# Attention and FFN block: inner product with 128-column weights, the eviction of the inner layer moved, one PSUM bank pair reassigned

## The diff under test

The weights of the inner product get 128 columns instead of 64: the host writes them twice side by side, so that the upper 64 partitions of the result repeat the lower ones, and only the lower ones are read. The larger weights are put into the right side of SBUF, which comes free later, so their load (GpSimd's queue, from f32 to bf16) is issued after `pU`, the end of the last product that uses the old contents, and not with the other constants. On VectorE `gev` is put ahead of `scale` in steps 3 to 10 and 12 to 15. The projection of tile 9, the second one in step 11, takes the bank pair of the last K' unit (pair 1) and not pair 2.

```diff
-    slot["o", 9] = 2
+    slot["o", 9] = slot["k", 15]
...
-    w2d_h = din("w2d", [128, 8 * M])
+    w2d_h = din("w2d", [128, 8 * 128])
...
-    w2d = sbl("w2d", [128, 8 * M], BF16)
...
-            g.dma_start(out=w2d[:, :], in_=w2d_h).then_inc(sFfn, 16)
...
         junk = sbr("junk", [128, D], BF16)
+        w2d = sbr("w2d", [128, 8 * 128], BF16)
...
-        g_ps = ps[0:M, BANK7 + 128:BANK7 + 256]
-        g15_ps = ps[0:M, BASE[SLOT["r", 15]]:BASE[SLOT["r", 15]] + 128]
+        g_ps = ps[:, BANK7 + 128:BANK7 + 256]
+        g15_ps = ps[:, BASE[SLOT["r", 15]]:BASE[SLOT["r", 15]] + 128]
+
+        @block.gpsimd
+        def _(g):
+            g.wait_ge(pU, 1)
+            g.dma_start(out=w2d[:, :], in_=w2d_h).then_inc(sFfn, 16)
...
                 for k in range(8):
-                    ins = t.matmul(g_ps, w2d[:, k * M:(k + 1) * M],
+                    ins = t.matmul(g_ps, w2d[:, k * 128:(k + 1) * 128],
                                    HT[:, (it % 2) * D + k * 128:(it % 2) * D + (k + 1) * 128],
                                    start=(k == 0), stop=(k == 7))
...
                 v.tensor_scalar(gTs[0:M, (it % 2) * 128:(it % 2) * 128 + 128],
-                                g15_ps if it == 15 else g_ps,
+                                (g15_ps if it == 15 else g_ps)[0:M, :],
                                 b2x[:, 0:1], None, ALU.add).then_inc(vG, 1)
...
                 if s >= 4:
                     norm2(s - 4)
+                if 3 <= s < LATE - 1:
+                    gev(s - 3)
                 scale(s)
                 if s == LATE - 1:
                     vrelu(s - 2)
                     zpre(s - 3)
                     gev(s - 2)
-                elif s >= 3:
-                    gev(s - 3)
             for s in range(LATE, NT + 1):
...
                 norm2(s - 4)
                 if s < NT:
+                    gev(s - 2)
                     scale(s)
-                    gev(s - 2)
...
-    w2d = np.zeros((2, M, 8, M), dtype=f32)
+    w2d = np.zeros((2, M, 8, 2 * M), dtype=f32)
...
         w2d[hh, rows, :, rows] = w2[hh]
+        w2d[hh, rows, :, M + rows] = w2[hh]
```

More of the change, by code:

```diff
@@ L612, in ffn_g_last @@
                         t.wait_ge(vH, (8 - NRA) * it + k - NRA + 1)
-                    ins = t.matmul(g15_ps, w2d[:, k * M:(k + 1) * M],
+                    ins = t.matmul(g15_ps, w2d[:, k * 128:(k + 1) * 128],
                                    HT[:, (it % 2) * D + k * 128:(it % 2) * D + (k + 1) * 128],
@@ L621, in _ @@
             for k in range(NRA, 8):
-                ins = t.matmul(ps[0:M, BANK7:BANK7 + 1], w2d[:, k * M:(k + 1) * M], b1h[:, k:k + 1],
+                ins = t.matmul(ps[:, BANK7:BANK7 + 1], w2d[:, k * 128:(k + 1) * 128], b1h[:, k:k + 1],
                                start=(k == NRA), stop=(k == 7))
@@ L1011, in _host_layout @@
         "b1c": by_half(get("L0_ffn_b1")),
-        "w2d": w2d.reshape(128, 8 * M),
+        "w2d": w2d.reshape(128, 8 * 128),
         "b2c": get("L0_ffn_b2").reshape(M, 1),
```

## What the kernel has to compute

```
queries, keys, values = x @ Wq + bq, x @ Wk + bk, x @ Wv + bv
logits = einsum('bik,bjk->bij', queries, keys)          # causal mask: -inf above the diagonal
probs  = softmax(logits, axis=1) / sqrt(1024)           # over the queries i
x = layernorm(x + (x + einsum('bij,bjv->biv', probs, values)))
s = x @ Win + bin_                                      # [.., 64]
h = relu(s[..., None] * W1 + b1)                        # [.., 64, 16]
g = einsum('btmh,mh->btm', h, W2) + b2                  # [.., 64]
x = layernorm(x + (x + g @ Wout + bout))
```

## Baseline

| what | value |
|---|---|
| time, median of 3 runs | 328.57 us (328.08 to 328.7) |
| the profiled execution's own time | 328.53 us |
| span of the slowest core (core 2) | 326.9 us; the cores: 325.3 to 326.9 us |
| TensorE busy | 300.7 us, 92% of the span |
| VectorE busy | 156.3 us, 48% |
| ScalarE busy | 152.3 us, 47% |
| chain that ended last | TensorE 80%, VectorE 7%, issue 4%, DMA 3% |
| mean granted clock of TensorE, cores | 0.984 to 0.987 |
| bytes moved, 106.2 to 122.6 us | 250 and 265 GB/s in two slices |
| mean of one matmul with 512 moving columns (L570), with 64 (L554) | 379 ns, 193 ns |

### Profiler output for the unedited kernel

How to read it: one execution, slowest core, us unless ns; L and a number is a source line. 1 busy time by engine, 2 the same in 40 slices (tenths; PEclk the granted TensorE clock), 3 DMA queues, 4 the chain that set the end, 5 groups by cost and what they waited for, 6 DMA issues and landing times.

```text
span 326.9 us, 5853 instructions; the slowest of 8 cores (325.3 to 326.9 us)
## 1 busy us (share of the span) xinstructions
PE 300.7 (92%) x2020; PEld 149.5 (46%) x2053; DVE 156.3 (48%) x372; ACT 152.3 (47%) x329; POOL 18.7 (6%) x35
## 2 busy tenths in 40 slices
PE   2689999999999999999999999999999988999960
PEld 0134444434466474445444455455455444554430
DVE  1143334440011013445675775674673675667675
ACT  3357000000521333355656766765755765766544
POOL 0003980000000000000000000000000000000000
PEclk9999999999999999999999999999999999999995
DMA  5998999999800870000001231131132131111114
GB/s 122 309 337 287 148 153 165 161 158 165 131 2 2 250 265 2 0 2 1 0 2 64 67 129 64 66 128 67 65 131 69 62 128 67 53 41 40 63 66 192
DMA packets 16254, 34.54 MB, mean 106 GB/s; under 512 B 2465, under 2 KB 4641, under 8 KB 16226
## 3 DMA queue, kind: packets, MB, share of 16 engines
q1 hardware_dynamic: 10016, 25.44, 23.5%
q0 software_dynamic: 6208, 8.73, 18.4%
q10 hardware_dynamic: 2, 0.00, 0.0%
HBM read 34.50 MB, written 8.39 MB: 131 GB/s over the span
## 4 chain that ended last, share of the span: by engine, by line
PE 80%; DVE 7%; issue 4%; DMA 3%; SPq 3%; ACT 2%; DVEq 1%; ACTq 0%
PE ps L526 16%; PE ps L570 16%; PE ps L236 15%; PE ps L542 12%; PE ps L279 9%; PE ps L349 4%; DMA P_sb<-xt 3%; PE ps L600 2%; PE ps L590 2%; SPq L467 2%; DVE xs_sb L719 1%; PE ps L362 1%; SPq L469 1%; DVE HT_sb L748 1%; PE ps L554 1%
## 5 line engine op out<-in xcount | busy, mean ns | idle before, releaser
L236 PE MATMUL ps<-wv_sb,xT_sb 128*128 128x512 bf16 x251 | 59.0, 390 | 5.4 <-DVE xT_sb L381 3.8
L570 PE MATMUL ps<-V_sb,P_sb 128*128 128x512 bf16 x262 | 62.0, 379 | 0.9 <-issue 0.5
L526 PE MATMUL ps<-xT_sb,Kp_sb 128*128 128x512 bf16 (+3 forms) x312 | 60.6, 346 | 0.5 <-issue 0.2
L542 PE MATMUL ps<-xT_sb,B_sb 128*128 128x512 bf16 x188 | 43.2, 379 | 0.6 <-DVE xs_sb L719 0.3
L236 PEld LDWEIGHTS ps<-wv_sb,xT_sb 128*128 128x128 bf16 x256 | 24.7, 99 | 40.1 <-issue 13.2
L915 ACT ACTIVATE HT_sb<-ps,b1x_sb,w1c_sb 128x128 bf16<-128x128 f32 x80 | 29.6, 459 | 28.2 <-PE ps L584 28.2
L526 PEld LDWEIGHTS ps<-xT_sb,Kp_sb 128*128 128x128 bf16 x320 | 29.3, 98 | 27.1
L570 PEld LDWEIGHTS ps<-V_sb,P_sb 128*128 128x128 bf16 x272 | 25.6, 98 | 29.4
L458 ACT ACTIVATE B_sb<-ps 128x1024 bf16<-128x1024 f32 x8 | 7.9, 1026 | 60.9 <-PE ps L279 60.9
L387 DVE TENSOR_TENSOR V_sb<-ps,bvb_sb 128x512 bf16<-128x512 f32 x32 | 19.9, 684 | 31.6 <-PE ps L236 31.6
L868 ACT ACTIVATE P_sb<-ps,eb_sb 128x1024 bf16<-128x1024 f32 (+7 forms) x24 | 20.7, 862 | 19.2 <-DVE eb_sb L685 19.1
(11 more groups left out here) (110 smaller groups left out, 245.3 us busy)
## 6 DMA issues: line engine op xcount, KB each, us to landing
xs_sb<-x SPq DMA_DIRECT2D x16, 512.0 KB, 4.5
z<-xs_sb SPq DMA_DIRECT2D x15, 512.0 KB, 2.8
Kp_sb<-wv SPq DMA_DIRECT2D x16, 256.0 KB, 9.7
P_sb<-xt SPq DMA_DIRECT2D x16, 256.0 KB, 10.4
xT_sb<-xt POOLq DMA_DIRECT2D x8, 256.0 KB, 11.3
wkT_sb<-wkT POOLq DMA_DIRECT2D x8, 256.0 KB, 22.9
wqT_sb<-wqT POOLq DMA_DIRECT2D x8, 256.0 KB, 23.9
P_sb<-wvT POOLq DMA_DIRECT2D x1, 2048.0 KB, 44.0
```

Of the source, the lines that this page charges most:

```text
L236: return t.matmul(ps[:, k * 1024 + vt * 512:k * 1024 + vt * 512 + 512], xT[:, kc * T + tt * 128:kc * T + tt * 128 + 128], wv[:, kc * D + v ...
L526: ins = t.matmul(ps[:, BASE[k] + s0:BASE[k] + s0 + sw], Kp[:, kc * T + jc * 128:kc * T + jc * 128 + 128], xT[:, kc * T + i0 + s0:kc * T + ...
L542: ins = t.matmul(ps[:, k * 1024 + h * 512:k * 1024 + h * 512 + 512], B[:, kc * D + oc * 128:kc * D + oc * 128 + 128], xT[:, kc * T + nt * ...
L570: ins = t.matmul(ps[:, k * 1024 + vt * 512:k * 1024 + vt * 512 + 512], P[:, o:o + 128], V[:, jc * VS + vt * 512:jc * VS + vt * 512 + 512], ...
```

## Forecast, written ahead of the run

TensorE was taken as the bound, busy 92% of the span with 80% of the chain. Savings of 3.1 + 1.1 + 1.0 - 0.8 = 4.4 us gave 324.1 us, between 322.4 and 326.0.

## On the chip

Run time went down by 1.5%.

The changed kernel takes 323.58 us (median of 4 runs, 323.41 to 324.02) against 328.44 us for the kernel before, timed with it on the same chip: a ratio of 0.9851, interval 0.9838 to 0.9864, or 4.9 us faster. The profiled execution took 324.02 us. In the profiled executions the spans of the eight cores have their median at 321.85 us after and 326.35 us before, 4.5 us apart; over all executions of the changed kernel it is 321.6 us.

A forecast was written before the change was run, and what follows sets the result against it.

The forecast's parts named there:

- the early eviction: On TensorE, evicting the inner layer before scaling P removes most of 1.2 us of waits, counted as 1.1 us.
- the bank pair: The other bank pair removes most of one 1.1 us wait on TensorE, counted as 1.0 us.
- the width term: In the inner product on TensorE, weights of 128 columns save about 0.22 us a tile, 3.1 us for 14 tiles.
- Its mechanism: In the inner product, eight matmuls took 0.66 us, 82 ns each, for narrow weights; 128 columns would make 54 to 62 ns.
- 14 tiles on the path: These tiles' inner products save 3.1 us; tiles 14 and 15 lie in a tail that VectorE and ScalarE bound.
- The give-back: Scaling P after the eviction delays the next residual and layer norm some 0.5 us; 0.8 us charged.
- The late load: Weights asked for at 104.7 us land in time; if near 130, TensorE stands 7.5 us, time about 331.5 us.

## Afterwards

### Why the time came out as predicted, and which step was wrong

The main cause of the 4.9 us is that TensorE no longer changes between weights of 64 columns and weights of 128. Each change costs 0.11 us, and the inner product made two per token tile. In the changed kernel with 64 columns put back alone, the time was 326.25 us against 323.58, and a tile's inner product took 0.66 us again in place of 0.44; by the spans that is 2.6 of 4.5 us. The other two parts, the early eviction and the bank pair, bring the rest.

- **Size of the width term: right.** The prediction took 0.66 us for eight matmuls, set it against what other shapes cost from start to start, and forecast 0.22 us a tile. The trace after shows 0.22 us.
- **Its mechanism: wrong.** The prediction spread the 0.66 us over the eight matmuls, 82 ns each, as the price of narrow weights. They start 58 ns apart on average before and 56 ns after. The loss sits at the two edges, and the runs tell a price per matmul from a price per change: with one narrow matmul among seven wide ones a tile lost 0.22 us, the same as with eight narrow ones; with three narrow ones, each between wide ones, it lost 0.67 us and the kernel took 333.48 us. The forecast came out because the change removes both edges of every group; for a kernel in which wide and narrow matmuls alternate it would have had the wrong sign.
- **It isn't the load of the weights.** With 96 columns one load took 123 ns against 98 ns with 128, and the time was 323.69 us, the same. What differs is when the load may begin: with 96 or 128 columns the first load of the group starts 0.21 us ahead of its matmul, with 64 columns the loader pauses 0.42 us and load and matmul are shown from the same moment. With one narrow matmul among wide ones, its load and the wide load behind it also start within 5 ns of their own matmuls, where the others of the group start 54 ns ahead or more. The partitions of the result change with the columns of the weights in all these runs, so they don't say which of the two sets the price.
- The Trainium skill, "TensorEngine Tiling (Array Packing)", section "Tiling Modes", lists 128x64 among the tilings of the array and says that changing the mode, and not just the tile, drains TensorE. The runs agree with a price for the change, about 0.11 us each way here; that these changes are such a change of mode, and that a drain fills the time, they don't show by themselves.
- The Trainium skill's "TensorE: Matmul & The Clock Gate", section "Weight-path perf modes", says that the fast weight load is on when the number of weights is 128. The loads of 98 ns against 123 ns agree, but no time was gained by it here, since the load with 96 columns was hidden as well.
- **What of it reached the end: a little less.** The prediction had 14 tiles on the path, 3.1 us; taking the width away alone cost 2.6 us by the median span and 2.7 us by the median time. In steps 11 to 15 the projection starts as soon as VectorE has evicted, with 64 columns put back as with 128. In the very step that the prediction measured it came 1.51 us behind the stream before and 1.38 us after, so there about 0.1 of the 0.22 us is lost, and 0.5 to 0.6 us in the five steps.
- **The early eviction: undersized.** The prediction counted waits of 1.2 us, as the trace before has them, 1.1 us of it gained and 0.8 us given back: 0.3 us net. With scaling P ahead of the eviction again, the rest as changed, those waits were 2.1 us, and the time was 325.22 us: a net worth of 1.35 us by the spans, 1.6 us by the medians. The three waits of the kernel before had each grown by about 0.2 us, since TensorE comes to the projection 0.22 us sooner, and a fourth had come up; a wait read from the kernel before was too small a price. The give-back was there: the transpose's wait for the layer norm in the last step rose from 0.3 to 0.7 us, and step 15 lost another 0.24 us.
- **The bank pair: right.** With the old bank pair put back alone the kernel lost 0.9 us of span and 1.0 us of time, 1.0 us forecast; the wait itself came back as 1.3 us.
- **The late load: no wait.** The prediction feared that the wider weights, loaded late, might land near 130 us; they landed about 115 us into the run, some 7 us ahead of their first use at 122.47 us.

Undone one at a time, the three parts are worth 2.6, 1.35 and 0.9 us of span, 4.85 us together, against 4.5 us for the whole; they need not add up, since the waits of one part depend on the others. The forecast of 4.4 us was so near partly by luck: the width term was taken 0.4 to 0.5 us too high and the eviction about 1.0 us too low, and the two errors offset each other.

### What to carry to other kernels

Look for groups of matmuls whose weights have another width than those around them, and read the cost at the edges of the group, from the end of the stream before to the start of the group behind, and not from the mean of a matmul; padding the weights with columns that nobody reads was free here, and padding to 96 was enough. Count the changes and not the narrow matmuls: where narrow weights must stay, put them together. When several parts of a change lie on one engine's path, a wait read from the old trace is not the price of removing it: here one grew from 1.2 to 2.1 us once TensorE was quicker, and another came back as 1.3 us, of which 0.9 to 1.0 us reached the end.

### What was not expected of the hardware

Weights of 96 columns took longest to load (123 ns; 109 ns for 64, 98 ns for 128) and cost nothing in time. Going from 128 columns to 64 or back cost 0.11 us each (0.22 us for two, 0.67 us for six), without an entry among TensorE's waits. With all eight narrow, the weight loader's pause of 0.42 us a tile shows it in the profile, as "issue". With one narrow matmul in the middle of wide ones the price was the same, but the pauses were only 0.1 us ahead of the narrow load and 0.07 us ahead of the next wide one, and the profile names nothing for them; there the distance between the groups shows it best.
